# An LSTM with residual on eight cores: GpSimd takes the first remainders of x, VectorE starts on the maxima of Wh at once, fewer warming matmuls

## The edit

GpSimd makes the two remainders of the first half of x that is loaded (places 8 to 15) ahead of those of Wx; VectorE no longer makes them and goes to the four maxima of Wh, with the first cell state behind all four. The zeroing covers only the 4 columns ahead of each core's own 64, where it covered all 68. The warming matmuls go from 20 to 6 ahead of the first products, from 3 to 8 ahead of the row matmul and from 8 to 6 behind the second scale matmul; those in step 1 stay at 3. The remainder of Wh is made in four pieces of 512 columns in steps 4 to 7, where it was eight of 256 in steps 4 to 11.

```diff
--- before.py
+++ after.py
@@ -45,8 +45,8 @@
 TILE_BANKS = BANKS - GATE_BANKS
 BANK = 512
 WARM_ENTRY = 8
-WARM_UP = 20
-BRIDGE = (3, 8)
+WARM_UP = 6
+BRIDGE = (8, 6, 3)
 TOP_BANK = 1
 
 H_SCALE = 2.0 ** 14
@@ -114,7 +114,7 @@
 
 FULL_FROM = {next(s.t for s in MAIN if not s.coarse): REGIONS,
              next(s.t for s in MAIN if not s.coarse and s.place < HALF): 2 * REGIONS}
-WLO_PIECES = 8
+WLO_PIECES = 4
 WLO_AT = 4
 W_PIECES = 2 * BLOCKS
 CUT_BY_DVE = 2
@@ -383,11 +383,11 @@
                 pool.wait_ge(s_stored, 16 * N_STORES)
                 run(REST)
 
-            nc.gpsimd.memset(h_hi[:].bitcast(I32), 0).then_inc(s_zero, 1)
-            nc.gpsimd.memset(h_lo[:].bitcast(I32), 0).then_inc(s_zero, 1)
-            nc.gpsimd.memset(c[:], 0.0).then_inc(s_zero, 1)
-            nc.gpsimd.memset(h_hat[:].bitcast(I32), 0).then_inc(s_zero, 1)
-            nc.gpsimd.memset(delta[:].bitcast(I32), 0).then_inc(s_zero, 1)
+            nc.gpsimd.memset(h_hi[:].bitcast(I32)[:, :, 0:ROWS // 2], 0).then_inc(s_zero, 1)
+            nc.gpsimd.memset(h_lo[:].bitcast(I32)[:, :, 0:ROWS // 2], 0).then_inc(s_zero, 1)
+            nc.gpsimd.memset(c[:, :, 0:ROWS], 0.0).then_inc(s_zero, 1)
+            nc.gpsimd.memset(h_hat[:].bitcast(I32)[:, :, :, 0:ROWS // 2], 0).then_inc(s_zero, 1)
+            nc.gpsimd.memset(delta[:].bitcast(I32)[:, :, :, 0:ROWS // 2], 0).then_inc(s_zero, 1)
 
             def rest_wx(k):
 
@@ -396,6 +396,14 @@
                     pool.wait_ge(s_wxhi["act"], 1)
                 nc.gpsimd.tensor_tensor(wx_lo[:, k], wx_raw[:, k], wx_hi[:, k].bitcast(F32), ALU.subtract).then_inc(s_wxlo, 1)
 
+            def rest_x(k):
+
+                pool.wait_ge(s_xhi[1][k], 1)
+                nc.gpsimd.tensor_tensor(x_lo[:, k, places(1)], x_sb[:, places(1), k], x_hi[:, k, places(1)].bitcast(F32),
+                                        ALU.subtract).then_inc(s_xlo[1], 1)
+
+            for k in range(BLOCKS):
+                rest_x(k)
             for k in range(BLOCKS):
                 rest_wx(k)
             pool.wait_ge(s_x[0], 16)
@@ -639,7 +647,7 @@
                     recur(s, O, 1).then_inc(s_o, 1)
                     if t == 1:
                         pe.wait_ge(s_tanh_g[0], t + 1)
-                        keep_warm(BRIDGE[0])
+                        keep_warm(BRIDGE[2])
                     for tile, kind, k in products_of(t):
                         project(tile, kind, k)
                     if s is not MAIN[-1]:
@@ -731,7 +739,7 @@
             def rest_wh(piece):
 
                 k, part = divmod(piece, WLO_PIECES // BLOCKS)
-                regions = slice(part * BLOCKS, (part + 1) * BLOCKS)
+                regions = slice(part * REGIONS * BLOCKS // WLO_PIECES, (part + 1) * REGIONS * BLOCKS // WLO_PIECES)
                 dve.wait_ge(s_whi["dve"], BLOCKS)
                 dve.wait_ge(s_whi["act"], 1)
                 nc.vector.scalar_tensor_tensor(wh_lo[:, k, regions], wh_raw[:, k, regions], w_scale[:, 0:1], wh_hi[:, k, regions],
@@ -879,14 +887,11 @@
                 dve.wait_ge(s_tanh_g[m], 1)
                 nc.vector.tensor_tensor(own(c, m), sig_if[:, m, 0], tanh_g[:, m], ALU.mult).then_inc(s_c[m], 1)
 
-            rest_x(1, 0)
-            rest_x(1, 1)
-            largest(0, 0)
-            largest(0, 1)
-            largest(1, 0)
+            for k in range(BLOCKS):
+                for part in range(2):
+                    largest(k, part)
             dve.wait_ge(s_zero, 5)
             first_c(0)
-            largest(1, 1)
             dve.wait_ge(s_wmax, W_PIECES + 1)
             nc.vector.tensor_reduce(w_max[:, :], w_max_of[:, :], AX_X, ALU.max).then_inc(s_wmax, 1)
             dve.wait_ge(s_wmax, W_PIECES + 2)
```

## The program it belongs to

```python
# x (32, 256, 256), h0 = cond_1024 (32, 256), Wx and Wh (256, 1024), b (1024,)
xW = einsum('ntd,dg->ntg', x, Wx) + b
def step(prev_h, prev_c, xw_t):
    a = xw_t + prev_h @ Wh
    i, f, o = (sigmoid(a[:, n*256:(n+1)*256]) for n in range(3))
    g = tanh(a[:, 768:])
    next_c = f * prev_c + i * g
    next_h = o * tanh(next_c)
    return next_h, next_c
# 256 steps in order, h starts at h0 and c at zero
out = x + (all h, in the order of time)
```

## Where the time went without the edit

| what | value |
|---|---|
| time, median of 3 runs | 165.29 us |
| time of the profiled execution | 164.28 us |
| its span on the slowest core | 162.5 us |
| spans of the eight cores | 159.9 to 162.5 us |
| TensorE busy | 149.4 us (92%) |
| VectorE busy | 115.0 us (71%) |
| GpSimd, remainders of Wx | 8.03 to 10.38 us and 12.33 to 14.79 us |
| ScalarE, first activation on a finished product | starts at 16.84 us |
| VectorE, high part of x, 128x512 | 1.38 us, from 9.28 us |
| TensorE, first injection of a step | starts at 22.90 us, after 0.70 us of idle time |
| second half of x, start of the GpSimd cast that waits for it | 18.47 us |

### Its profile

The page is one execution under the profiler, slowest core; times in us unless marked ns, Lnnn a source line. Parts: engine busy times, 40 slices in busy tenths (PEclk is TensorE's granted clock), DMA queues, the critical chain, the costliest instruction groups (busy, mean ns, idle before and its releaser), DMA issues.

```text
span 162.5 us, 6534 instructions; the slowest of 8 cores (159.9 to 162.5 us)
## 1 busy us (share of the span) xinstructions
PE 149.4 (92%) x2556; PEld 126.1 (78%) x2558; DVE 115.0 (71%) x584; ACT 93.7 (58%) x448; POOL 17.5 (11%) x35
## 2 busy tenths in 40 slices
PE   6289978899999999999899999999999999999970
PEld 2035546568787777789899999999999999999970
DVE  1149679998998978776857666666666676867775
ACT  3030868778778776765655655655654554554550
POOL 6056140000000000000000000000011122122121
PEclk9999999999999999999999999999999999999997
DMA  3898000000000000000000000000000020100110
GB/s 65 187 269 277 12 4 4 0 4 0 0 4 2 4 0 0 6 4 0 6 0 4 4 4 0 4 8 0 4 4 4 2 71 4 65 6 4 71 48 17
DMA packets 2485, 4.75 MB, mean 29 GB/s; under 512 B 528, under 2 KB 1040, under 8 KB 2448
## 3 DMA queue, kind: packets, MB, share of 16 engines
q1 hardware_dynamic: 2448, 4.27, 9.4%
HBM read 3.22 MB, written 1.05 MB: 26 GB/s over the span
## 4 chain that ended last, share of the span: by engine, by line
PE 84%; DVE 8%; issue 5%; ACT 2%; DVEq 0%
PE psum L617 38%; PE psum L605 20%; PE psum L536 17%; PE psum L529 7%; DVE xw_coarse L723 2%; PE psum L560 1%; DVE prod L803 1%; DVE prod L798 1%; ACT sig_if L465 1%; ACT tanh_c L474 1%; DVE x_lo L728 1%; DVE c L809 1%; DVE h_hat L758 1%; DVE ones L716 0%; DVE verdict L943 0%
## 5 line engine op out<-in xcount | busy, mean ns | idle before, releaser
L617 PE MATMUL psum<-h_hat,wh_hi 128*128 128x64 f16 x880 | 56.2, 193 | 1.0 <-DVE h_hat L758 1.0
L465 ACT ACTIVATE sig_if<-psum 128x128 f32<-128x128 f32 x110 | 30.9, 281 | 33.8 <-PE psum L617 33.6
L617 PEld LDWEIGHTS psum<-h_hat,wh_hi 128*128 128x128 f16 x880 | 40.6, 97 | 2.4 <-DVE h_hat L758 1.8
L617 PE MATMUL psum<-h_hat,wh_lo 128*128 128x64 f16 x576 | 42.4, 192 | 0.0
L798 DVE TENSOR_TENSOR prod<-sig_if,c 128x64 f32<-128x64 f32 x110 | 24.6, 224 | 25.0 <-ACT sig_if L465 25.0
L605 PE MATMUL psum<-xw_hi,eye_scaled 128*128 128x192 f32 (+1 forms) x108 | 34.9, 324 | 0.7 <-ACT tanh_g L467 0.7
L474 ACT ACTIVATE tanh_c<-c 128x64 f32<-128x64 f32 x110 | 22.2, 248 | 17.4 <-DVE c L809 17.4
L617 PEld LDWEIGHTS psum<-h_hat,wh_lo 128*128 128x128 f16 x576 | 31.0, 97 | 0.0
L605 PE MATMUL psum<-xw_lo,eye_scaled 128*128 128x192 f32 (+1 forms) x108 | 29.4, 273 | 0.0
L467 ACT ACTIVATE tanh_g<-psum 128x64 f32<-128x64 f32 x110 | 25.5, 232 | 0.0
L803 DVE TENSOR_TENSOR prod<-sig_if,tanh_g 128x64 f32<-128x64 f32 x110 | 24.0, 218 | 0.0
(11 more groups left out here) (82 smaller groups left out, 164.1 us busy)
## 6 DMA issues: line engine op xcount, KB each, us to landing
wx_raw<-Wx SPq DMA_DIRECT2D x2, 512.0 KB, 8.1
x_sb<-x SPq DMA_DIRECT2D x2, 512.0 KB, 8.1
wh_raw<-Wh SPq DMA_DIRECT2D x4, 256.0 KB, 8.1
y<-y_sb SPq DMA_DIRECT2D x3, 256.0 KB, 2.5
y<-y_sb SPq DMA_DIRECT2D x1, 128.0 KB, 1.9
y<-y_sb SPq DMA_DIRECT2D x2, 64.0 KB, 1.7
eye_sb<-eye SPq DMA_DIRECT2D x1, 64.0 KB, 7.5
bias_sb<-bias SPq DMA_DIRECT2D x1, 4.0 KB, 8.1
```

Source lines behind the costliest of these rows:

```text
L465: nc.scalar.activation(sig_if[:, m].rearrange("p f c -> p (f c)"), gate_psum(s, m)[:, 0:2 * COLS], ACT.Sigmoid, scale=unscale).then_inc(s_ ...
L617: done = nc.tensor.matmul(gate_psum(s, bank)[:, at * COLS:(at + 1) * COLS], weights[:, k, r], state[:, k, first:first + COLS], start=False ...
```

## Forecast, written ahead of the run

The later of TensorE's queue and VectorE's maxima at the row matmul was taken to bound the prologue. A 1.9 us gain there less 0.3 us for longer pieces gave 1.6 us, so 163.7 us, range 162.7 to 165.1.

## Measured

The edit hardly moved the run time (+0.38%).

The changed kernel takes 165.48 us (median of 20 runs, 164.81 to 168.57) and the kernel before 165.11 us in the same comparison (median of 20). The ratio is 1.0038 with a 95% interval of 1.0021 to 1.0055: slower by about 0.4%. I had forecast 163.7 us. One of the 20 executions of each kernel took over 1.5% longer than its fastest (168.57 and 176.71 us), and all ratios and averages of spans leave such executions out.

What follows compares the result with a forecast made beforehand.

Steps and rivals of the forecast that it cites:

- only step 4 is bound by VectorE: Steps: Wh's remainder pieces grow from 0.48 to about 0.75 us; step 4 loses 0.27 us, later steps are bound by TensorE.
- TensorE's queue ends 1.9 us earlier: Prologue: fewer warming matmuls ahead of the products bring TensorE's end from 19.67 to about 17.8 us.
- the rest keeps its length: Behind the row matmul: scale, Wh's high part and last copy keep their length, the steps follow, the shift is kept.
- the 17.8 that I had: Prologue: products end near 16.0 us and eight warming matmuls carry TensorE to about 17.8 us, where it was 19.67.
- five products at the slow rate: Prologue: after six warming matmuls ending near 11.3 us, five products run slowly, the others at 0.23 us each.
- VectorE would be level with TensorE: Prologue: Wh lands at 15.5 to 17.2 us, VectorE is ready at 16.7 to 18.4, ending the wait where loads are late.
- The way to a slower time that I named: First steps: fewer warmers and 1.1 us idle ahead of the first injection, 0.70 before, leave TensorE slow; time 167 us.

## Looking back

### Why the prediction was wrong

The forecast was 1.6 us faster and the kernel is 0.6 us slower (ratio 1.0038), a miss of 2.2 us. Three terms make it up: the prologue gave about 0.5 us where I had 1.9 (1.4 us of the miss), three steps and not one grew (0.5 us), and a gap that I did not have costs 0.3 us. The first is the largest miss; the second is the largest loss in the kernel, and without it the time only comes back to that of the kernel before.

**Main cause of the loss: the remainder of Wh in four pieces.** I said that only step 4 is bound by VectorE, so that the longer pieces (0.75 us for 0.48) cost 0.27 us once, and that TensorE binds the later steps. This step failed. Steps 4, 5 and 6 each grew from 2.43 to 2.69 us; with four pieces put alone into the kernel before, the ratio was 1.0031 (1.0011 to 1.0052) and the part behind the prologue 0.76 us longer; with eight pieces put back into the changed kernel the ratio was 1.0006 (0.9975 to 1.0038) and the three steps were at 2.43 us again. I had followed the chain of waits, which names TensorE from 34.77 us on. But VectorE ran from the state to the next product without idle time, and the state of step 6 was ready only about 0.04 us before TensorE took it up: the engines were level. A chain names the one that came last, not the slack of the other. Nothing needed the pieces early either, as the first matmul that reads them starts at 53.4 us before and 52.9 us after.

**The largest miss: the prologue gained about 0.5 us, not 1.9.** I took it that TensorE's queue ends 1.9 us earlier and that the rest keeps its length. This step failed too. I had read it from one core, core 2, whose row matmul was the latest of all (19.60 us). On that core it came at 17.92 us, near the 17.8 that I had, but partly by luck: the products began 0.7 us earlier than I reckoned and took 0.4 us longer, and it was VectorE and not TensorE that set the end. The other cores did not follow. Cores 0 and 3 were at 17.16 and 17.10 us before and stayed near (16.98 and 17.30 after), and core 1 went from 18.88 to 20.36. On the profiled executions the row matmul came 0.47 us earlier on average (18.46 to 17.99 us), and the latest first injection was 0.75 us later. Three things took the gain:

- GpSimd at work beside VectorE. I had seen that VectorE's remainders of x took 3.44 us for this reason, and took them away, but did not ask what GpSimd's longer work would now meet. The profile before had a second sign of it: the cast of x to its high part took 0.48 to 1.38 us on the eight cores, each time begun inside GpSimd's first remainder and ended 0.28 us behind it (on core 2 begun at 9.28 and ended at 10.66 us, the remainder at 10.38). In the changed kernel it takes 0.43 us on every core, since GpSimd begins only behind it. So the collision did not go, it moved to later casts. GpSimd met the second cast of Wx, which took 0.64 to 2.20 us instead of 0.43 on every core, and the first cell state ahead of the last maximum, which took 0.22 to 2.03 us. With GpSimd held back until the cast was done, the ratio fell from 1.0038 to 1.0001 (0.9975 to 1.0026) while the part behind stayed the same: about 0.6 us came back, all of it in the prologue (intervals that overlap a little, but the slowest core went from 163.73 to 163.04 us over the recorded executions). The Trainium skill, GPSIMD Engine Reference, section "1. Specifications", says that GpSimd shares its SBUF interfaces with VectorE and contends with instructions that have two SBUF inputs or run in a 2-port perf mode. The trace agrees: the first cell state, a product of 128x64 with two SBUF inputs, is of the kind that stretches, and the one-input maxima of 128x512 kept their 0.69 us beside GpSimd.
- TensorE's slow rate. I reckoned five products at the slow rate. The 16 products took 5.10 to 6.74 us on the cores where they ran without a break, 4.0 before. On core 1 the granted clock fell to 0.5 from 15 to 18 us, after the idle gap of 2.13 us among the products; on cores 4 and 7 the records show 0.5 from 9 to about 15 us, with gaps of 0.56 and 0.59 us ahead of the first product. Core 3 had a gap of 0.77 us there and ran its products at the high rate, so the gap alone does not decide. The kernel before has 1.00 from 12 to 18 us on all cores. With twenty warming matmuls put back the 16 products took 4.0 us on all eight cores, but the eight cores' spans, averaged over the executions, were 0.63 us longer still: the slow rate takes back only a part of what the fewer warmers give.
- The maxima of Wh come late. On cores 2, 3 and 5 the row matmul waited 0.46 to 1.70 us for VectorE, behind the eight warmers (on core 3 mostly for the stretched first cell state), so fewer matmuls gave nothing there. That VectorE would be level with TensorE, and end the wait on some cores, I had foreseen, but I took nothing off the 1.9 us for it.

The first cell state can be seen on core 4 of the changed kernel, VectorE and then GpSimd; they end 0.09 us apart, at 16.8 us:

```profile
14.82 2.03 DVE L888 TENSOR_TENSOR c<-sig_if,tanh_g 128x64 f32<-128x64 f32 x1
```

```profile
12.06 4.70 POOL L397 TENSOR_TENSOR wx_lo<-wx_raw,wx_hi 128x1024 fp32r<-128x1024 f32 x2
```

And on core 1 the clock, in the busy times by stretch (the number before the last two is the granted clock):

```profile
12.00:14.00 2.00, 0.18 (x1) 0.00 (x0) 1.95 (x1) 0.63 (x1) 1.97 (x1) 1.00 1.02 312
14.00:16.00 2.00, 1.69 (x5) 1.35 (x6) 1.44 (x3) 1.09 (x4) 1.67 (x1) 0.75 0.93 190
16.00:18.00 2.00, 2.00 (x6) 1.57 (x5) 0.63 (x2) 0.80 (x4) 0.70 (x1) 0.50 0.34 97
```

**A gap that no part of the sum had.** In step 1 VectorE stands still for 0.24 us between two products, on every core, and the step is 0.32 us longer. Two one-element memsets where the two removed instructions had stood made it vanish: step 1 took 2.14 us again and the part behind the prologue fell from 140.76 to 140.44 us. Why it depends on them is open.

**The way to a slower time that I named,** TensorE slow through the first steps after 1.1 us of idle time ahead of the first injection, did not happen in the profiled execution: all eight cores have a clock of 1.00 from 20 to 30 us. It is real, though, one wait earlier. With three warmers instead of eight ahead of the row matmul it idled up to 3.11 us, the clock fell to 0.5 around the first step on five cores, and the ratio was 1.0043 (1.0023 to 1.0063).

The sum as measured: 0.79 us for the pieces and 0.32 us for the gap make 1.11 of the 1.13 us behind the prologue. The ratio of 1.0038 is 0.6 us of 165.1. What is left, about 0.5 us, is what the prologue gave, where I had put 1.9. The spans recorded over many executions say the same: the slowest core takes 0.6 us more than in the kernel before (163.7 for 163.1) and the average one 0.7 (162.2 for 161.5).

Not settled: how the three takers of the prologue's gain share it, since the loads land over 2 us apart between cores and executions and each core is bound by another of them. Only GpSimd's part was taken out by an experiment; the other two are read from the traces.

### What to carry to other kernels

Before work is made larger on an engine that the chain does not name, read when its result is ready against when the other engine takes it: 0.04 us of slack is none. When work moves to GpSimd, list what VectorE runs in the time that GpSimd's operations now cover, and guard the short casts on the path with a wait. Before an instruction is moved to GpSimd, look for one of VectorE that is already longer than usual beside it: the cast of x at 1.38 us for 0.43 was one. Where loads land at different times on each core, judge a prologue by all cores and several executions, and cut the span at the first step: here that cut separated 1.13 us, equal on all cores, from a prologue that varied by over 3 us.

### What was not expected of the hardware

- VectorE can stand for 0.24 us between two instructions that wait for nothing, at a place that depends on the number of instructions ahead of it; two more instructions moved it out of the step.
- A VectorE product of 0.22 us that started inside a GpSimd subtraction of two tensors lasted up to 2.03 us and ended 0.08 to 0.09 us behind it in the changed kernel. A cast of 0.43 us lasted up to 2.20 us and ended 0.28 to 0.29 us behind it, on all eight cores. Where GpSimd's next subtraction followed at once, the cast still ended 0.28 us behind the first: it was held to the end of the subtraction in which it began, and not by the next.
- Idle time of 1.65 us ahead of one small matmul was followed by a granted clock of 0.50 on some cores (two of the kernel with eight pieces) and by no fall on others with as much or more (1.70 us on core 3 of the changed kernel, 1.95 us on core 5 of the kernel with eight pieces): the length of the gap alone did not decide it.
